# Order of the joined pairs in a third-order feature kernel: small and large pairs in turn

## What was changed

The list of the large joined pairs is put in another order. Chunks per pair were 2, 3, 3, 4, 4, 3, 4, 5, 5, 6, 6, 6, 6 and are 2, 3, 3, 4, 5, 4, 5, 3, 6, 4, 6, 6, 6. Pair (14, 21), with three chunks and three extra tiles, now stands ahead of (6, 5); pair (11, 15), with four chunks and two extra tiles, ahead of (4, 3). Nothing else is edited; all that is derived from the list follows it.

```diff
-JOINED = [(20, 27), (19, 23), (18, 22), (13, 17), (12, 16), (14, 21), (11, 15),
-          (9, 10), (7, 8), (6, 5), (4, 3), (2, 1), (0, -1)]
+JOINED = [(20, 27), (19, 23), (18, 22), (13, 17), (9, 10), (12, 16), (7, 8), (14, 21), (6, 5), (11, 15),
+          (4, 3), (2, 1), (0, -1)]
```

## The computation

```python
pw = x[:, pairs[:, 0]] * x[:, pairs[:, 1]]
tp = x[:, trips[:, 0]] * x[:, trips[:, 1]] * x[:, trips[:, 2]]
feats = jnp.concatenate([x, pw, tp], axis=1)
h = feats @ W + b
mu = jnp.mean(h, axis=-1, keepdims=True)
var = jnp.var(h, axis=-1, keepdims=True)
hn = (h - mu) * jax.lax.rsqrt(var + LN_EPS) * gamma + beta
return jax.nn.relu(hn)
```

## Baseline

| | |
|---|---|
| time, median of 3 runs | 868.33 us (868.16 to 868.53) |
| profiled execution | 868.55 us, span 866.7 us |
| TensorE (PE) busy | 855.2 us, 99% |
| VectorE (DVE) busy | 753.7 us, 87% |
| ScalarE (ACT) busy | 323.2 us, 37% |
| mean traffic of the DMA engines | 163 GB/s |
| granted clock of TensorE | 0.999 |

### Profiler output for the unedited kernel

How to read it: one execution, slowest core, us unless ns; L and a number is a source line. 1 busy time by engine, 2 the same in 40 slices (tenths; PEclk the granted TensorE clock), 3 DMA queues, 4 the chain that set the end, 5 groups by cost and what they waited for, 6 DMA issues and landing times.

```text
span 866.7 us, 10625 instructions
## 1 busy us (share of the span) xinstructions
PE 855.2 (99%) x3742; PEld 705.9 (81%) x3742; DVE 753.7 (87%) x923; ACT 323.2 (37%) x376; POOL 6.2 (1%) x23
## 2 busy tenths in 40 slices
PE   8999999999999999999999999999999999999996
PEld 6888788888888888888888888888888888888885
DVE  6998998998898989879988898898988958778777
ACT  3432233433343334333333333333334533334231
POOL 2000000000000000000000000000000000000000
PEclk9999999999999999999999999999999999999999
DMA  8978400422647574735819348363281382737201
GB/s 266 300 228 301 145 25 13 158 95 111 203 111 221 148 253 142 261 104 172 277 51 360 100 159 281 107 231 104 98 324 49 98 255 85 223 89 248 79 1 48
DMA packets 78141, 141.40 MB, mean 163 GB/s; under 512 B 9321, under 2 KB 9577, under 8 KB 78089
## 3 DMA queue, kind: packets, MB, share of 16 engines
q1 hardware_dynamic: 65833, 117.86, 42.9%
q10 hardware_dynamic: 12256, 22.88, 7.8%
HBM read 126.09 MB, written 14.61 MB: 162 GB/s over the span
## 4 chain that ended last, share of the span: by engine, by line
PE 96%; DVE 2%; DMA 1%; issue 0%; ACT 0%; ACTq 0%; DVEq 0%
PE psum L1031 32%; PE psum L1033 32%; PE psum L1032 32%; DVE acc L945 1%; DMA w_raw<-w 1%; PE psum L1051 1%; PE psum L1056 0%; DVE w_lo L918 0%; DVE a_lo L911 0%; ACT w_hi L844 0%; ACT prod L855 0%; DVE stats L997 0%; DVE acc L996 0%; DVE sums L903 0%; DVE sums L901 0%
## 5 line engine op out<-in xcount | busy, mean ns | idle before, releaser
L1031 PE MATMUL psum<-w_hi,a_hi 128*128 128x512 f32 x1234 | 480.2, 389 | 2.2 <-DVE acc L945 2.2
L1032 PE MATMUL psum<-w_lo,a_hi 128*128 128x512 f32 x1234 | 480.1, 389 | 0.0
L1033 PE MATMUL psum<-w_hi,a_lo 128*128 128x512 f32 x1234 | 480.1, 389 | 0.0
L844 ACT CAST w_hi<-w_raw 128x1024 fp32r<-128x1024 f32 (+1 forms) x328 | 286.2, 890 | 482.4 <-PE psum L1033 317.4
L918 DVE TENSOR_TENSOR w_lo<-w_raw,w_hi 128x1024 fp32r<-128x1024 f32 (+1 forms) x328 | 330.1, 1018 | 61.2 <-ACT w_hi L844 60.7
L1031 PEld LDWEIGHTS psum<-w_hi,a_hi 128*128 128x128 f32 x1234 | 231.7, 188 | 50.8 <-DVE w_lo L918 3.0
L1033 PEld LDWEIGHTS psum<-w_hi,a_lo 128*128 128x128 f32 x1234 | 231.7, 188 | 48.2
L1032 PEld LDWEIGHTS psum<-w_lo,a_hi 128*128 128x128 f32 x1234 | 231.7, 188 | 48.0
L945 DVE SCALAR_TENSOR_TENSOR acc<-psum,scale,acc 128x512 f32<-128x512 f32 x296 | 206.8, 747 | 37.1 <-PE psum L1033 36.7
L935 DVE TENSOR_TENSOR w_raw<-w_raw 128x1024 f32<-128x1024 f32 (+1 forms) x136 | 155.5, 1143 | 1.2 <-DMA w_raw<-w 0.8
L890 DVE TENSOR_TENSOR prod<-left,right 128x512 f32<-128x512 f32 (+1 forms) x50 | 34.3, 686 | 0.0
(11 more groups left out here) (47 smaller groups left out, 71.5 us busy)
## 6 DMA issues: line engine op xcount, KB each, us to landing
w_raw<-w SPq DMA_DIRECT2D x16, 1536.0 KB, 10.1
w_raw<-w SPq DMA_DIRECT2D x12, 1024.0 KB, 6.4
w_raw<-w SPq DMA_DIRECT2D x14, 768.0 KB, 5.4
w_raw<-w SPq DMA_DIRECT2D x8, 1280.0 KB, 7.6
w_raw<-w SPq DMA_DIRECT2D x18, 512.0 KB, 5.5
q_list<-prod ACTq DMA_DIRECT2D x35, 256.0 KB, 2.4
left<-q_list SPq DMA_DIRECT2D x9, 512.0 KB, 3.7
p_list<-prod ACTq DMA_DIRECT2D x16, 256.0 KB, 7.8
```

The lines of the kernel that those rows point to most:

```text
L844: nc.scalar.copy(w_hi[0:rows, unit.ring:unit.ring + unit.width, :], w_raw[0:rows, unit.raw:unit.raw + unit.width, :]).then_inc(hi_ready, 1)
L1031: nc.tensor.matmul(psum[:, bank, :], hi, wh, start=start, stop=False, skip_group_check=True)
L1032: nc.tensor.matmul(psum[:, bank, :], hi, wl, start=False, stop=False, skip_group_check=True)
L1033: return nc.tensor.matmul(psum[:, bank, :], lo, wh, start=False, stop=stop, skip_group_check=True)
```

## Expected

The prediction took TensorE to bound the kernel where the change acts, with VectorE the nearest second. It summed 868.3 + 0 = 868.3 us and predicted 868.4 us, range 867.5 to 871.5.

## On the chip

Run time stayed within half a per cent, up by 0.13%.

The changed kernel took 869.48 us (median of 19 runs, 868.44 to 870.77) against 868.33 us for the kernel before (19 runs, 867.33 to 869.44). The ratio is 1.0013, 95% interval 1.0007 to 1.0019: slower by about 1.1 us, clear of noise, and inside the 0.2% that the forecast counts as no change.

A forecast was written before the change was run, and what follows sets the result against it.

The forecast's parts named there:

- TensorE bounds the stretch and there is nothing to gain: From the fourth pair on TensorE is full, 40.00 us per 40 us window; at most 2.2 us of drain waits, none expected.
- small pairs set apart press VectorE less: Small pairs load VectorE most; parted by large ones they press less, which pays nothing while TensorE is full.
- a late load: Between (14, 21) and (6, 5): a load twice as long with no lead stops TensorE 11 us, giving 879 us.
- 868.3 + 0: The whole kernel: the time before, 868.3 us, plus no expected change, giving 868.3 us.
- the term set to zero: The change's expected net effect on the whole kernel: 0 us added to 868.3 us.
- 1.0 us of lead: At (14, 21) to (6, 5): lead that covers 13.2 us of load and preparation against 12.2 us of TensorE work.
- the wrong block: B12 of (6, 5), said to take a slot the third extra tile of (14, 21) holds until its low part.
- when TensorE needs the weights of the late block: For B12 of (6, 5): after 12.2 us of remaining P4 and P1 matmuls, besides whatever VectorE is ahead.
- Within 0.2%: Whole kernel: time changes by no more than 0.2%, chance 0.81; slower 0.16, faster 0.03.

## Afterwards

### Why the prediction was right in time and wrong about where the cost is

The forecast was 868.4 us with a range of 867.5 to 871.5 us and no change beyond 0.2% as the likeliest outcome. Measured were 869.48 us, a ratio of 1.0013 (1.0007 to 1.0019).

**The main cause.** The change costs one stall of TensorE of 0.77 us, at 293 us, of a kernel of 868 us. Pair (9, 10), with five chunks, was moved ahead of (12, 16), with four. The load of a weight block of (12, 16) has to wait for the last sum of (9, 10); it then takes 7.24 us, and VectorE has only 6.75 us of work for that time. VectorE waits 0.67 us for it at a sum of weight blocks, and behind that sum, in VectorE's fixed order, stands the drain (the addition into the accumulator) of two PSUM banks that TensorE needs for the single tile between the two pairs. With this one move alone the kernel took 869.45 us (ratio 1.0015, 1.0007 to 1.0024). With the whole new order and that drain put one unit earlier, the load as late as ever, it took 868.38 us (ratio 1.0000, 0.9991 to 1.0009), and TensorE had no gap. With the load issued 1.7 us earlier and the drain in its old place it took 868.65 us (ratio 1.0006, 0.9997 to 1.0014), and the gap was gone too. The trace puts 0.78 us in that stretch. The medians differ by 1.15 us; the interval of their ratio gives 0.6 to 1.7 us and holds the 0.78 us, so nothing shows that the rest is real.

**That TensorE bounds the stretch and there is nothing to gain: right.** The prediction read 178 or 179 matmuls in each window of 40 us as a full engine. After the change every window of 20 us from 100 us to the end of the products still has 89 or 90 but the one with the stall, which has 86. TensorE's waits for drains went from 2.2 to 2.7 us; none was recovered.

**That small pairs set apart press VectorE less, and that this pays nothing: it pays nothing.** VectorE was busy 753.6 us instead of 753.7 us. Its idle time moved between its causes (ahead of the low parts from 61.2 to 66.5 us, ahead of the drains from 37.1 to 31.9 us) and the sum stayed.

**That at most a late load could cost, between (14, 21) and (6, 5): this is the step that failed.** The sum was "868.3 + 0", and the term set to zero measured 0.78 us. The kind of event was right and the place was wrong. The prediction looked for the shortest room by the slots of the extra tiles, and found 1.0 us of lead enough; in the trace after, no sum of VectorE waits for a load at that boundary, and the only such wait in the whole execution is the 0.67 us at 289 us. It also took the wrong block there. By the kernel's table of slots the three extra tiles of (14, 21) lie in slots 17, 11 and 5, and B12 of (6, 5) goes into slots 18 to 23. The first block that waits for the low part of the third extra tile is B11, and TensorE needs it in the first unit of the pair. It was issued at 413.33 us, ScalarE waited 6.34 us for it and VectorE 4.48 us for ScalarE:

```profile
420.93 2.00 ACT L844 CAST w_hi<-w_raw 128x1024 fp32r<-128x1024 f32 x2 [6.34 <-DMA w_raw<-w]
422.01 1.23 DVE L918 TENSOR_TENSOR w_lo<-w_raw,w_hi 128x1024 fp32r<-128x1024 f32 x1 [4.48 <-ACT w_hi L844]
```

TensorE had work in hand for all of it and no gap (90 matmuls in each of the windows from 400 to 440 us).

The prediction did not look at the boundary that the first move makes. There a block is loaded into slots that the sums of the pair before read, and between the last of these sums and the first sum that needs the new data the room fell from 10.6 us to 7.4 us (281.94 to 289.36 us, wait included), while the load grew from three chunks to four.

**And it priced the wait by the wrong user.** It asked when TensorE needs the weights of the late block. They were in time: with the drain moved ahead VectorE still waited 0.75 us for the load and TensorE had no gap there. What TensorE missed was an unrelated drain, which was in line behind the wait. In the kernel before VectorE waits 0.80 us for a load too, at 314.82 us, and TensorE's windows there are full:

```profile
314.82 1.23 DVE L935 TENSOR_TENSOR w_raw<-w_raw 128x1024 f32<-128x1024 f32 x1 [0.80 <-DMA w_raw<-w]
```

**How far the stall can grow.** With that load issued 3.05 us later the kernel took 870.90 us (ratio 1.0033, 1.0020 to 1.0046), and in its profiled execution the gap of 1.86 us was followed by 3.4 us at a granted clock of half speed, a further 1.7 us. The gap of 0.51 us in the changed kernel was followed by full clock (1.00 in each window of 20 us). The Trainium skill (TensorE: Matmul & The Clock Gate, "HAM oscillation — how this bites in real kernels") describes waits for a DMA after which matmuls run at the lower clock, and prices them at the slow time times (1 - 1.2/2.4); the trace agrees on the price: 17 matmuls where 23 or 24 fit is 6 or 7 x 0.227 us = 1.4 to 1.6 us, and the way from the early gap to the end grew by 1.62 us beyond what the gap took (2.97 - 1.35 us).

**The verdict on the size.** Within 0.2% was given 0.81 and came true, in part by luck: the stall was 0.77 us and not 2, since the load was late by only 0.67 us, and the prediction had not looked at that load.

### What to carry to other kernels

When an order of stages is changed in a kernel whose main engine is full, look at every new boundary: for each buffer that one stage reads last and the next one loads, set the load's time against the work that the waiting engine has in between. Here a wait of an engine that runs in fixed order cost what stood behind it in line, not what it waited for; put the drains that free banks ahead of operations that can wait for a transfer. A shared slot counter that is coarser than its slots (here the last sum of five chunks, where the four slots of the next block needed only the one before it) gives away time that a load may need: with the exact one the load was issued 1.7 us earlier, took 5.6 us instead of 7.24 us, and the gap was gone.

### What the runs showed of the hardware

In one profiled execution a gap of TensorE of 1.86 us was followed by 3.4 us at half the clock. Gaps of 0.51 and 0.59 us at the same place were not, and neither was one of 1.67 to 1.73 us at 92 us, which all six profiles have and behind which the granted clock stayed at 1.00; in the kernel before it is

```profile
93.74 0.47 PE L1031 MATMUL psum<-w_hi,a_hi 128*128 128x512 f32 x1 [1.67 <-DVE acc L945]
```

So what decided between 1.7 and 1.86 us is open; it was seen once. The same block of 1024 KB took 7.24 us from issue to landing when it was issued at 282.03 us and 5.57 us when it was issued at 284.69 us, and 5.6 us in the kernel that issued it 1.7 us earlier than the first; what slowed the first was not tried. The start differs from execution to execution of the same code: the mean granted clock in the first 20 us lay between 0.83 and 1.00 in the six profiles, and the matmul after the early gap began between 92.47 and 94.25 us, more than the effect that was studied. A difference of under 1 us is better read between two fixed instructions of the trace than from the span.
